# Wider value matmuls and unread matmuls beside the maxima in a two-layer attention kernel

### Which function is being tuned?

```python
attn = jnp.einsum('bhqd,bhkd->bhqk', q, k) * scale
attn = jax.nn.softmax(attn, axis=-1)
out = jnp.einsum('bhqk,bhkd->bhqd', attn, v)
...
def l2norm(t):
    return t / jnp.clip(jnp.linalg.norm(t, axis=-1, keepdims=True), 1e-12)
```

### What was edited?

Three things change. A value matmul takes 32 columns of weights rather than 16, its own head's and the next head's, so that it writes all 32 partitions of its strip (the last head keeps 16); what lands in the added partitions is not used. Beside each of the 32 maxima ahead of the second attention PE runs one more matmul, 128 rows by 128 columns by 512, into bank 2, which nobody reads. The lower bound of the squared norms in the local attention is taken by a second reduction, over pairs of a sum and the constant, instead of an operation with a scalar.

```diff
+        sq2 = sb("sq2", [128, 2, LH, 2])
...
+                step(nc.vector.memset(sq2[:, :, :, :], 1e-24))
...
                             if s == 0:
                                 stack_loaded(l, n)
+                            mm(bank[2][:, :], identb, selb[:, 0:S], start=True, stop=True)
                             r = mm(o[:, :], *score_operands(n, s), start=True, stop=True)
...
+                        def rows_of(head):
+
+                            return 16 if head == H - 1 else 32
+
...
                             for k, hh in enumerate(TURN):
-                                r = mm(bank[5][32 * hh:32 * hh + 16, :], vaug[u][:, t, GRP * g + hh, :],
+                                head = GRP * g + hh
+                                m, a = rows_of(head), (t * H + head) * 16
+                                r = mm(bank[5][32 * hh:32 * hh + m, :], vaug[u].rearrange("p t h c -> p (t h c)")[:, a:a + m],
                                        pt[(v + k) % PTB], start=(t == 0), stop=(t == NT - 1))
...
-                            link(nc.vector.tensor_reduce(a, by_head(sqr[m % 2]), axis=AX.X, op=ALU.add))
-                            ts(a, a, 1e-24, None, ALU.max).then_inc(f_ss, 1)
+                            link(nc.vector.tensor_reduce(sq2[:, m % 2, :, 0], by_head(sqr[m % 2]), axis=AX.X, op=ALU.add))
+                            nc.vector.tensor_reduce(a, sq2[:, m % 2, :, :], axis=AX.X, op=ALU.max).then_inc(f_ss, 1)
```

### What did one profiled run look like?

One profiled execution on the slowest core, in us unless ns is written; L12 is line 12 of the kernel. 1 busy time (PEld: TensorE's weight loads), 2 busy tenths in 40 slices (PEclk: granted clock), 3 DMA queues, 4 the chain that ended last, 5 costly groups with the idle time before them and its releaser, 6 DMA issues. The chain is left out here.

```text
span 3094.5 us, 40220 instructions
## 1 busy us (share of the span) xinstructions
PE 2470.3 (80%) x13102; PEld 1186.1 (38%) x13102; DVE 1722.4 (56%) x3824; ACT 1704.2 (55%) x3827; POOL 546.3 (18%) x699
## 2 busy tenths in 40 slices
PE   2789877878689987777878897878787898787777
PEld 1227412535323732253532462235452255224444
DVE  1754574656383466456547346564746735657473
ACT  0464365766355435666726543576663643577574
POOL 0112102121021211313001121130301122012120
PEclk9789677898887967889878896799997879799898
DMA  5201210000110121000011021000002012100000
GB/s 198 64 26 46 56 42 1 1 1 4 54 42 21 46 56 42 1 1 1 5 54 42 23 72 48 23 1 1 1 8 67 26 50 72 32 12 1 1 1 31
DMA packets 95302, 98.43 MB, mean 32 GB/s; under 512 B 12864, under 2 KB 79680, under 8 KB 94656
## 3 DMA queue, kind: packets, MB, share of 16 engines
q1 hardware_dynamic: 90992, 87.32, 9.5%
q0 software_dynamic: 4096, 8.40, 1.0%
HBM read 52.03 MB, written 42.86 MB: 31 GB/s over the span
## 5 line engine op out<-in xcount | busy, mean ns | idle before, releaser
L1240 ACT ACTIVATE stage_memory<-banks 128x512 f32<-128x512 f32 x1024 | 543.5, 598 | 344.7 <-PE banks L874 341.8
L1577 DVE TENSOR_REDUCE mx<-banks 128x1 f32<-128x512 f32 x896 | 561.0, 684 | 195.1 <-PE banks L861 193.8
L890 PE MATMUL banks<-stage_memory 128*16 128x512 f32 x2048 | 334.4, 732 | 81.6 <-ACT stage_memory L1256 81.2
L874 PE MATMUL banks<-stage_memory 51*128 51x512 bf16 x1024 | 366.8, 452 | 33.0 <-ACT stage_memory L1240 33.0
L861 PE MATMUL banks<-stage_memory 48*128 48x512 bf16 x896 | 343.1, 467 | 47.8 <-DMA stage_memory<-scr_parts 25.2
L1343 ACT ACTIVATE stage_memory<-banks,lm,nrm 128x192 f32<-128x192 f32 (+1 forms) x512 | 249.1, 513 | 0.2
L1743 POOL TENSOR_TENSOR rs<-ve,mhalf 128x4 f32<-128x4 f32 x49 | 49.7, 1016 | 1029.1 <-DVE ve L1416 1027.0
L1769 POOL TENSOR_TENSOR stage_memory<-stage_memory,tab 128x512 f32<-128x512 f32 x128 | 162.7, 1272 | 352.7 <-ACT stage_memory L1301 332.4
L1687 DVE TENSOR_REDUCE lm<-banks 128x4 f32<-128x768 f32 (+1 forms) x128 | 112.5, 879 | 147.9 <-PE banks L1070 147.6
L861 PEld LDWEIGHTS banks<-stage_memory 48*128 48x128 bf16 x896 | 64.7, 98 | 322.7 <-DVE mx L1577 173.9
L1611 DVE TENSOR_TENSOR stage_memory<-stage_memory,banks 128x352 f32<-128x352 f32 (+1 forms) x144 | 78.9, 548 | 160.8 <-PE banks L953 62.0
(11 more groups left out here) (227 smaller groups left out, 4763.3 us busy)
## 6 DMA issues: line engine op xcount, KB each, us to landing
stage_memory<-scr_parts SPq DMA_DIRECT2D x256, 96.0 KB, 2.6
scr_parts<-stage_memory SPq DMA_DIRECT2D x34, 384.0 KB, 2.6
scr_parts<-stage_memory SPq DMA_DIRECT2D x34, 256.0 KB, 2.9
stage_memory<-scr_x SPq DMA_DIRECT2D x24, 256.0 KB, 3.3
mw<-in_moe_w SPq DMA_DIRECT2D x1, 4900.0 KB, 21.4
scr_parts<-stage_memory SPq DMA_DIRECT2D x34, 128.0 KB, 2.8
scr_y<-stage_memory SPq DMA_DIRECT2D x8, 448.0 KB, 3.0
fw<-in_ffn_w SPq DMA_DIRECT2D x1, 3114.0 KB, 27.8
```

Source lines behind the costliest of these rows:

```text
L874: mm(bank[(3, 4, 6)[v % 3]][:, :], kst[rows_k, n, pair, t * 128:(t + 1) * 128], qst[rows_k, n, pair, :], start=True, stop=True).then_inc(s ...
L890: r = mm(bank[5][32 * hh:32 * hh + 16, :], vaug[u][:, t, GRP * g + hh, :], pt[(v + k) % PTB], start=(t == 0), stop=(t == NT - 1))
L1240: fn(pt[v % PTB], bank[(3, 4, 6)[v % 3]][:, :], ACT.Exp, scale=float(DH) ** -0.5) \
L1577: nc.vector.tensor_reduce(mx[n % 2][:, c:c + 1], bank[i % 3][:, :], axis=AX.X, op=ALU.max).then_inc(a_mx, 1)
```

### How long did it take before?

| | before |
|---|---|
| time, median of 3 runs | 3073.45 us (3070.12 to 3078.41) |
| time of the profiled execution | 3096.2 us |
| its span | 3094.5 us |
| PE busy | 2470.3 us (80%) |
| VectorE (DVE) busy | 1722.4 us (56%) |
| ScalarE (ACT) busy | 1704.2 us (55%) |
| GpSimd (POOL) busy | 546.3 us (18%) |
| mean granted TensorE clock | 0.848 |

### What happened to the run time?

Change in run time: +1.4%.

The kernel became slower: 3109.01 us (median of 4 runs, 3103.51 to 3120.31) against 3071.78 us before (median of 4, the three runs given above and one more), a ratio of 1.0136 with a 95% interval of 1.0093 to 1.0179. The prediction was 3000 us, 2940 to 3078.

The account below looks back on a forecast made before the run. The prediction took TensorE's granted clock in the attentions as the loose end, with VectorE pacing the maxima ahead of the second attention. Sum: 3073 - 24 - 52 = 2997, predicted 3000 us, range 2940 to 3078.

Parts of the forecast that it names:

- The step that failed: Maxima ahead of the second attention: nearly gapless PE lifts the clock to 2.4 GHz; 6 us a turn net, 24 us in all.
- The predicted way to slower: Ahead of the second attention: clock answers to neither, 1.9 us instead of 1.39 over 64 pairs, 3105 us; slower: 0.14.
- The second step that failed: Attentions: wider value matmuls hold the clock up; 8 us each second, 5 each first attention, 52 us over four turns.
- A term put at nothing: Local attention's squared norms: the extra VectorE operation replaces one of about the same size, counted as nothing.

### Why was the prediction wrong?

**Main cause.** The kernel became slower because of the unread matmuls beside the 32 maxima ahead of the second attention. They run for the most part at 1.2 GHz, where PE needs 1.08 us for a maximum's two matmuls, while VectorE's reduction takes 0.69 us; the stage of these maxima passes from VectorE's pace to PE's and grows from 135.0 to 164.7 us over the four turns, 29.7 us. With these matmuls taken out of the change the kernel took 3069.07 us (1.0016 of before, against 1.0136 with them); the kernel before with these matmuls alone took 3094.95 us (1.0102, 31 us).

**The step that failed: the clock would "rise to 2.4 GHz after a few pairs" and "stay up while VectorE sets the pace".** The prediction took PE from waiting on VectorE to being busy nearly without a gap, and concluded that the granted clock would follow; from that it took 24 us of gain, in place of the 30 us of loss. The clock did not follow. With one unread matmul a maximum the stage ran at 0.54 to 0.64 of full speed: of its 40 to 43 us a turn, 3 to 11 were at the high level, and these came late, behind 16 fp32 matmuls in a row. With two, PE was busy 32.72 of 33.60 us at 0.50, and the level rose only as those fp32 matmuls ended. With a burst of 16 unread matmuls ahead, which kept PE from idling while it waits for a DMA, the stage began at 2.4 GHz and fell to 1.2 in the middle of the alternation, in all four turns; in the 4.10 us of the first turn before the fall a maximum took 0.75 us, so the prediction had the cost at the high level nearly right and the level wrong. A high busy share in the profile was no ground to expect the high level, and it overstates how dense the work is: PE's recorded durations cover the way through the array, 0.61 us for a matmul that starts 0.40 to 0.57 us after the one before.

**The predicted way to slower had the right condition and nearly the right price.** It said that, should the clock answer neither to the unread matmuls nor to the wider values, the turn of one PSUM bank would become reduction, extra matmul and score, 1.9 us a pair of maxima instead of 1.39, 3105 us in all. Measured 3109. The mechanism is different: not the turn of one bank, but PE as the slowest engine, four matmuls at 0.54 us or 2.16 us a pair in the straight run of the first 16 maxima. That the price came so near is in part luck: 2.16 us over all 64 pairs would be 49 us, and the stage grew by 29.7, since in its second half other steps stand between the maxima and a part runs at the high level. Slower was given a chance of 14%, although the profile before showed next to nothing of the high level in this stage (0.53).

**The second step that failed: the wider values holding the clock up in the attentions, 52 us.** With the wide values alone the kernel took 1.0017 of before (0.999 to 1.0044) at a mean clock of 0.856 against 0.858. The sets of four value matmuls themselves became slightly longer, 1.066 us for 1.052 at the high level and 1.934 for 1.907 at the low (medians over the records that lie wholly at one level): over 256 sets 4 to 7 us of PE time, as far as PE is what is waited for. The estimate compared a first attention at 0.91 with a second at 0.78; but the level in the attentions differs as much between turns of one kernel (second attentions of the kernel before: 0.72 to 0.85, 124 to 141 us), and nothing in the rows tied it to the columns of the value matmul.

**A term put at nothing was a gain.** The prediction said that the second reduction, which sets the lower bound of the squared norms in the local attention, replaces an operation of about the same size: nothing. Its median is the same, 170 ns for 172, but 48 of the 128 operations with the scalar were stretched to as much as 1.27 us while GpSimd worked, 54 us in all where 48 unstretched ones are 8, and none of the reductions is. With the reduction alone the kernel took 0.9962 of before (0.993 to 0.9993), 11 us less, and the first level of the local attention went from 547.9 to 535.0 us over four turns.

**The sum.** Each part of the change by itself: unread matmuls +31 us, reduction -12 (0.9962 of 3074), wide values +5 if anything, +24 together, against 42 by the ratio of the whole (1.0136) or 37 by its medians. The parts' intervals, 25 us either way for the unread matmuls, cover the difference; how it is shared out stays open. Taken out of the whole, the unread matmuls are worth 37 us (1.0136 against 1.0016).

### What carries over to other kernels?

An unread matmul that is to hold TensorE's clock up is work at the low level until the clock has risen: cost it at 1.2 GHz against the engine that sets the pace, and look in the trace of this very alternation for a rise before counting on one. Read the maximum beside the median of a small operation: a median of 172 ns with a maximum of 1266 can mean that some were held up by another engine. The timeline shows whether the long ones end with that engine's operation, and a form that is not held up can be worth more than its size.

### What did the runs show of the hardware?

- Matmuls that alternate between 128 and 48 rows start 0.54 us apart at 1.2 GHz, the weight load (0.10 us) beginning 0.44 us after the end of the one before. With two 128-row matmuls next to each other, these two start 0.40 us apart and the changes of shape take 0.53 and 0.57. The Trainium skill, "TensorEngine Tiling (Array Packing)", section "Key Properties", says that changing the tiling mode, not just the tile, drains the engine. The longer steps at a change of shape go with that but do not single it out: where all the matmuls of the alternation had 48 rows, starts were 0.57 us apart too where the half of the rows changed, and 0.40 and 0.45 within a half.
- VectorE's operation with a scalar on 128x8 fp32 in SBUF took 1.25 us beside GpSimd's two-input operation and ended with it, the reduction 0.17 us. Of 80 such operations that overlapped one of GpSimd's 48 were stretched, each to GpSimd's end; of the rest 24 began in its last 0.3 us and 8 beside another, smaller one. The 81 reductions that overlapped one took at most 173 ns. The Trainium skill, "SBUF — State Buffer", section "SBUF: two separate sides", says that a VectorE operation in a 2-port mode, or with two inputs in SBUF, and a GpSimd operation share one pair of ports as an exclusive lock, held for a whole instruction, and that the loser blocks. The stretched operations agree; the 32 that ran unstretched beside GpSimd do not, and no run here shows in which mode an operation ran.
- With two unread matmuls a maximum the granted clock stayed at 0.50 through 33.6 us of the first turn in which PE was busy 32.72 us, 29 us of it almost only with bf16 matmuls and then 3.6 us with 16 fp32 ones. Behind these it was at the high level in each of the four turns. Behind the same 16 matmuls it did not rise in any turn where the unread matmuls had the 48-row shape. It fell in the middle of an alternation that had begun at the high level. Which property of the work decides is not settled by these runs.
